# Fewer streamed columns in the mask matmuls of a windowed attention

### What does this kernel compute?

```python
q, k, v = heads(x @ Wq.T, 16), heads(x @ Wk.T, 4), heads(x @ Wv.T, 4)      # 16 features a head
q, k = rotary(rms_norm(q)) * q_gain, rotary(rms_norm(k))
mask = (pos[:, None] >= pos[None, :]) & (pos[:, None] - pos[None, :] < 64)
scores = jnp.einsum('bhqd,bhkd->bhqk', q, repeat(k, 4)) / 4
scores = jnp.where(mask, scores, jnp.finfo(scores.dtype).min)
y = jnp.einsum('bhqk,bhkd->bhqd', softmax(scores), repeat(v, 4))
```

### What does the change do?

Each mask matmul streams and writes only the 32 query columns (of each 64) that belong to its pass. In the other 32 columns `hot` is zero for the rows of the pass, so that a mask matmul added zeros there before.

```diff
-                        pe.matmul(B_SCORES[g][:, at_col:at_col + n * W].rearrange("p (u q) -> p u q", u=n),
-                                  table[rows_of(g), m, :], hot[rows_of(g), m, :].unsqueeze(1).broadcast_to([BR, n, W]),
+                        mine = slice(BR * m, BR * m + BR)
+                        pe.matmul(B_SCORES[g][:, at_col:at_col + n * W].rearrange("p (u q) -> p u q", u=n)[:, :, mine],
+                                  table[rows_of(g), m, :], hot[rows_of(g), m, mine].unsqueeze(1).broadcast_to([BR, n, BR]),
                                   start=(m == 0 and (guarded or bl % 2 == 0)), stop=False, skip_group_check=True)
```

### What does the profiler show before the change?

One profiled execution on the slowest core, in us unless ns is written; L12 is line 12 of the kernel. 1 busy time (PEld: TensorE's weight loads), 2 busy tenths in 40 slices (PEclk: granted clock), 3 DMA queues, 4 the chain that ended last, 5 costly groups with the idle time before them and its releaser, 6 DMA issues.

```text
span 3017.0 us, 75500 instructions
## 1 busy us (share of the span) xinstructions
PE 2801.0 (93%) x25924; PEld 2277.3 (75%) x25924; DVE 2297.0 (76%) x5983; ACT 1746.8 (58%) x3589; POOL 500.9 (17%) x1047
## 2 busy tenths in 40 slices
PE   5789999999999999999999999999999999999976
PEld 4677778877777877777777777777777777777765
DVE  6577787777788777788777788777788777788753
ACT  2356565566655566665566655566656556656553
POOL 4111111111111111111111111101111111111110
PEclk8899999999999999999999999999999999999997
DMA  2000000000000000000000000000000000000000
GB/s 69 8 11 17 17 17 3 14 17 17 17 17 4 13 17 17 17 17 13 4 17 17 17 17 17 3 14 17 17 17 17 3 14 17 17 17 17 4 11 15
DMA packets 42050, 45.04 MB, mean 15 GB/s; under 512 B 2640, under 2 KB 41360, under 8 KB 42000
## 3 DMA queue, kind: packets, MB, share of 16 engines
q1 hardware_dynamic: 42000, 44.40, 4.8%
HBM read 21.32 MB, written 16.78 MB: 13 GB/s over the span
## 4 chain that ended last, share of the span: by engine, by line
PE 68%; DVE 16%; issue 7%; ACT 4%; DMA 3%; DVEq 1%; POOL 0%; SPq 0%; ACTq 0%; POOLq 0%
PE Q L380 18%; PE Y L464 12%; PE HID L440 11%; PE Q L594 4%; PE Q L621 3%; PE HID L388 3%; PE Q L857 3%; DVE a_s L1440 2%; PE Q L644 2%; DMA out<-x 2%; DVE x L1348 2%; ACT a_qz L1170 2%; PE Q L757 2%; PE Q L794 1%; PE Q L873 1%
## 5 line engine op out<-in xcount | busy, mean ns | idle before, releaser
L989 ACT ACTIVATE f_r<-HID,b1c 128x512 f32<-128x512 f32 x512 | 355.1, 694 | 386.0 <-PE HID L440 333.7
L464 PE MATMUL Y<-w2t,f_hh 128*128 128x256 f32 x2048 | 539.4, 296 | 8.5 <-DVE f_hl L1334 8.5
L464 PE MATMUL Y<-w2t,f_hl 128*128 128x256 f32 x2048 | 512.4, 283 | 0.0
L440 PE MATMUL HID<-ff_xh,w1t 128*128 128x512 f32 x1024 | 440.1, 430 | 22.2 <-ACT f_hh L990 16.1
L1334 DVE TENSOR_TENSOR f_hl<-f_r,f_hh 128x512 fp32r<-128x512 f32 x512 | 351.2, 686 | 85.2 <-ACT f_hh L990 80.6
L440 PE MATMUL HID<-ff_xl,w1t 128*128 128x512 f32 x1024 | 410.9, 401 | 0.0
L464 PEld LDWEIGHTS Y<-w2t,f_hh 128*128 128x128 f32 x2048 | 390.1, 190 | 22.0 <-DVE f_hl L1334 14.5
L464 PEld LDWEIGHTS Y<-w2t,f_hl 128*128 128x128 f32 x2048 | 391.1, 191 | 7.4
L990 ACT ACTIVATE f_hh<-HID,b1c 128x512 fp32r<-128x512 f32 x512 | 354.4, 692 | 0.0
L440 PEld LDWEIGHTS HID<-ff_xh,w1t 128*128 128x128 f32 x1024 | 195.9, 191 | 100.8 <-issue 31.7
L1440 DVE TENSOR_TENSOR a_s<-Q,cst 128x512 f32<-128x512 f32 x384 | 246.2, 682 | 27.8 <-PE Q L594 27.7
(11 more groups left out here) (197 smaller groups left out, 7519.1 us busy)
## 6 DMA issues: line engine op xcount, KB each, us to landing
x<-in_x SPq DMA_DIRECT2D x32, 512.0 KB, 4.2
out<-x SPq DMA_DIRECT2D x32, 512.0 KB, 3.1
b_vm<-b_v SPq DMA_DIRECT2D x64, 96.0 KB, 2.1
x<-in_w SPq DMA_DIRECT2D x2, 512.0 KB, 4.3
a_s<-in_w_qkv SPq DMA_DIRECT2D x1, 768.0 KB, 5.0
cst<-in_const SPq DMA_DIRECT2D x1, 645.0 KB, 6.1
ff_xn<-in_w SPq DMA_DIRECT2D x1, 512.0 KB, 7.0
f_r<-in_w SPq DMA_DIRECT2D x1, 512.0 KB, 6.7
```

Source lines behind the costliest of these rows:

```text
L440: mm = pe.matmul(banks[fb % 2][:], w1t[:, k, fb * P:(fb + 1) * P], src[:, k, :], start=(k == 0 and j == 0), stop=(k == KB - 1 and j == 1))
L464: mm = pe.matmul(Y[t // 2][:, (t % 2) * D:(t % 2 + 1) * D], h[:, fb % 2, t * P:(t + 1) * P], w2t[:, fb, :], start=False, stop=(fb == FB - ...
L989: act.activation(f_r[:, fb % 2, :], banks[fb % 2][:], ACT.Relu, bias=b1c[:, fb:fb + 1]).then_inc(f_rr, 1)
```

### What were the times without the change?

| | |
|---|---|
| time, median of 3 | 3016.64 us (3013.68 to 3021.11) |
| profiled execution | 3018.86 us, span 3017.0 us |
| PE busy | 2801.0 us (93%), 25924 matmuls |
| DVE, ACT, POOL busy | 2297.0 us (76%), 1746.8 us (58%), 500.9 us (17%) |
| chain that ended last | PE 68%, DVE 16%, issue 7%, ACT 4%, DMA 3% |
| granted TensorE clock | 0.977 in the mean; 0.50 from 1509.10 to 1511.00 us, a stretch with the first tile's masks and scores |
| matmuls of 136 columns | 295 ns into contiguous columns (L609), 292 ns into runs of 17 of 32 columns (L639) |

### What was predicted before the run?

TensorE, running its instructions in order and busy 93% of the span, bounds the kernel. Halved mask rounds save 21 us in later tiles plus 5 us in the first, 26 us; 70% passes, 18 us: 2998 us, range 2987 to 3011.

### Faster or slower?

About level: a run takes 0.17% less time than it did.

In 20 executions each the median goes from 3014.85 us (3010.92 to 3021.11) to 3010.03 us (3005.01 to 3015.74), a ratio of 0.9983 with a 95% interval of 0.9976 to 0.9990. A later comparison (23 and 11 executions) gave 3016.97 and 3010.62 us, ratio 0.9978 (0.9970 to 0.9987). So the change is faster, by 3 to 7 us in the first and 4 to 9 us in the second; 18 us were forecast.

What follows compares the result with a forecast made beforehand.

Steps and rivals of the forecast that it cites:

- What the masks cost TensorE: Mask rounds cost their streamed columns; halving them saves 21 us in later tiles and 5 us in the first, 26 us.
- Writing runs of 32 of 64 columns: Mask output in runs of 32 columns should cost nothing, as matmuls writing runs of 17 of 32 columns already show.
- How much of it passes: 70% of the TensorE saving reaches the end, 18 us; the last-ending chain gives TensorE 68% of the span.
- the way to a slower kernel: Saved time idles ahead of waits, half clock comes more often, some 0.5 us of matmuls per sequence: about 3027 us; slower 0.04.
- its likeliest case: Whole kernel at 2998 us, 18 us saved; faster by over 0.3% was given 0.82.

### Why the forecast had the direction right and the size wrong

The main cause is two losses of about the same size. Of 26 us of saved TensorE work only 11.5 us pass at full clock, where 18 were forecast, because three of the four places of the saving have a wait behind them that does not move with the masks. And the time saved in the first tile of each sequence, all but waited away by TensorE, brought the half clock more often, which took back 5 to 7 us of what the other tiles gained. With the masks of the later three tiles alone halved the kernel took 3003.61 us, 13.4 us less than the 3016.97 us before, at a clock of 0.978; with the first tile's halved as well it took 3010.62 us at 0.973; with the first tile's alone it was 5.8 us slower than before.

**What the masks cost TensorE: right.** The forecast took the work of a round as its streamed columns and summed up 26 us. The traces show 0.17 us less from the first mask to the last scores in a first tile (0.81 to 0.64 us) and 0.21 us in each of three later ones (0.56 to 0.35 us up to the second score round): 0.80 us a sequence, 25.6 us over 32. Writing runs of 32 of 64 columns cost nothing that could be seen: 256-column mask rounds went at a step of 0.12 us, like the 256-column rounds of the scores.

**How much of it passes: wrong.** The forecast let 70% through, by the share of TensorE in the chain that ended last. Steps from one sequence's first mask to the next one's, taken where the trace shows no half clock (undisturbed steps), went from 89.72 to 89.36 us: 0.36 of the 0.80 us a sequence came through, 45%. The share of a whole chain says little of four given places; each has its own next wait, and these were in the trace of before. Behind the first tile's scores the net needs a PSUM bank that ScalarE is reading, and its matmul stands 1.15 us behind the first mask whether the last scores start 0.81, 0.64 or, with no masks, 0.46 us after that point. TensorE's wait for ScalarE there totals 16.1 us with these masks as before, 21.1 to 21.4 us with them halved and 25.0 us without them. Behind the second, a wait for VectorE's `ff_xl` leaves the 1.39 us from first mask to next net matmul as they were. Behind the third, a wait for VectorE's `a_y` takes 0.08 of 0.21 us. Only behind the fourth nearly all is gained (1.42 to 1.23 us). This step alone would have given 11.5 us in place of 18.

**The clock: named, but as the way to a slower kernel and at 4%.** The forecast said that saved time can turn into idle time ahead of waits and bring half clock, for a time of 3027 us, and gave its likeliest case none of it. Its price for that, some 0.5 us in each of 32 sequences, makes 16 us, less than the 18 us let through, so 3027 us does not follow from it. And the half clock is at work in the likeliest case too. Its sum has no term for it. The median clock went from 0.977 to 0.973; in the 23 executions of the kernel before, those with 0.981 took 3009.22 and 3010.28 us and those with 0.975 took 3019.76 to 3022.37 us, some 1.8 us for each 0.001 by a line through all of them. By that 0.004 is worth 7 us, an estimate; the difference between the 11.5 us at full clock and the measured 6.4 and 4.8 us is 5 to 7 us. Between the whole change (0.973) and its later three tiles (0.978) the line gives 9 us, and 7.0 were measured. The traces give the same price another way: 26 steps of the kernel before took 9.3 us more than 26 undisturbed ones, with 30.7 us at half clock, and without the first tile's masks 20.3 us more, with 68.2 us. Filling the first tile's saved time with the same short rounds once more brought the clock to 0.978 to 0.979 and the time to 3014.19 us against 3015.18 before; leaving the first tile's masks out altogether raised the idle time there to 0.41 us, with a clock of 0.972 and 8.1 us more. So the loss goes with the idle time and not with the shape of the rounds. It does not go with the length of a step either: an undisturbed one took 89.65 us with the first tile's masks halved (clock 0.973) and 89.66 us with them halved and issued twice (0.978 to 0.979). The runs changed the idle time and the streamed columns together, so they don't tell these two apart.

Why there: the stretch ahead of the first tile is the thinnest of the loop. The busy time of the engines in two windows before the first tile, one of the kernel before (at full clock) and one of the changed kernel, and in the window that follows the latter (columns: length, then busy us of PE, PEld, DVE, ACT, POOL, then the granted clock, DMA share, GB/s):

```profile
2676.50:2681.50 5.00, 3.25 (x20) 2.32 (x18) 4.91 (x14) 3.54 (x10) 3.56 (x5) 1.00 0.04 10
```

```profile
1502.90:1507.30 4.40, 2.82 (x42) 1.95 (x42) 4.23 (x14) 3.44 (x10) 3.80 (x8) 1.00 0.19 45
1507.33:1510.73 3.40, 3.40 (x12) 3.02 (x12) 3.23 (x10) 2.53 (x6) 0.63 (x2) 0.50 0.00 0
```

TensorE was busy for 65% and 64% of these stretches, against 93% of the span, and in the changed kernel the stretch behind it, wholly busy, went at half clock. All 9 half-clock stretches in the loop of the trace before, and all 10 after, begin within 1.7 us of a first tile's masks, and away from this place no 5 us of either loop had TensorE busy for less than 80%. In the second and later tiles, which also wait more than before, the clock was not seen to suffer: with them alone halved it stayed at 0.978. That it is the thin stretch that makes the first tile sensitive is the reading of these rows; no run put idle time at another point of that stretch.

The Trainium skill, TensorE: Matmul & The Clock Gate, section A second HAM failure mode: psum-queue depth-cycling, tells of a kernel that idles briefly between groups of matmuls often enough for the clock to swing between its two levels, and loses throughput by it. This case agrees: no idle stretch of TensorE around the first tile was over 0.80 us, the change added 0.15 us, and the clock fell from 0.977 to 0.973, also where the first tile's masks alone were halved.

**What stays open.** With the masks of the later three tiles alone halved the kernel gained 13.4 us where its undisturbed steps account for 12 us, and with those of the last two alone 11.7 us where they account for 15 (0.46 us x 32, more than the 0.32 us seen at the two places), with a median clock like that of before in both; five executions each don't settle such differences. Which kernel of the two is faster isn't shown. The second tile's saving has one more wait behind it: TensorE's wait for VectorE's residual totals 30.8 to 31.6 us in the kernels with that tile's masks halved and 23.7 to 26.7 us in the others.

### What carries over to other kernels?

Price each place of a saving by its own next wait in the trace: which release does the instruction behind it need, and when does that come? Saved TensorE time ahead of a release that doesn't move is idle time, and on a stretch where TensorE already idles in short pieces it can lower the granted clock, so that removing work makes the kernel slower: here by 5.8 us. Compare the mean granted clock of both kernels over many executions, take undisturbed steps by themselves, and make such a change only at the places where the saving passes: here the later tiles, with twice the gain of the whole.

### What was not expected of the hardware?

- Taking 0.17 us of TensorE work out of a step of 90 us, at one place, cost 5.8 us over 32 sequences (3022.76 against 3016.97 us), and taking out all 0.35 us of the first tile's mask work cost 8.1 us (3023.28 against 3015.18 us).
- One kernel's executions on one chip spread by 13 us (3009.22 to 3022.37 us) and were nearly in the order of their mean granted clock (0.981 to 0.975): the noise of this measurement was mostly the clock.
- Mask rounds of 128 columns, four matmuls and four weight loads each, kept a step of 0.06 us (2047.12 to 2047.52 us for seven steps), so issuing eight instructions in a round was no limit at that width.
